# Moving the high-half copy of a turned tile behind the block in each slot, its low half behind the state steps, and the bias seed one slot ahead

### What is the reference?

```python
x = x + L0(x)     # reaction-diffusion step: neighbours in both directions
x = x + L1(x)     # relu(x @ Wd + bd) @ Wu + bu + x, then a layer norm; weights picked per layer
x = x + L2(x)     # the same form, with other weights
h = gelu(x @ W1 + b1); h = ln(h, g1, be1)            # 512 -> 2048
phi = ln(h @ W2 + b2, g2, be2)                       # 2048 -> 512
for l in range(16):
    s = (1 - a[l]) * s + a[l] * phi[l]
    if (l + 1) % 4 == 0:                             # "mix" layers
        s = ln(gelu(concat([s, ckpt]) @ Wt + bt), gt, bet)
    s_list.append(s)
x = x + stack(s_list)
```

### What was edited?

In ScalarE's program of a slot, the block's three passes (`hidden`) come first, then the seed, now for block g + 2 and no longer for g + 1, then the high halves of turned tiles (`turn`, called by a helper that is renamed), then all other events, as before. In VectorE's program the low halves of turned tiles (`turn`) move from ahead of the events (the state tile's steps, the stencil, the weights' low halves) to behind them, still ahead of `adapted`, the first part of an adapter's layer norm.

```diff
@@ ScalarE
             for g in sorted(SLOT):
-                if 0 <= g + 1 < NQ and is_seeded(g + 1):
-                    seed(g + 1)
-                for e in SLOT[g]:
-                    early(e)
                 if 0 <= g < NQ:
                     hidden(g)
+                if 0 <= g + 2 < NQ and is_seeded(g + 2):
+                    seed(g + 2)
+                for e in SLOT[g]:
+                    halve(e)
                 for e in SLOT[g]:
                     event(e)
@@ VectorE
                 for e in SLOT.get(g - 1, ()):
                     bottleneck(e)
-                for e in SLOT[g]:
-                    turn(e)
                 for e in SLOT.get(g - 1, ()):
                     if e[0] in ("CW",):
                         event(e)
                 for e in SLOT[g]:
                     if e[0] not in ("CW",):
                         event(e)
+                for e in SLOT[g]:
+                    turn(e)
                 for e in SLOT[g]:
                     adapted(e)
```

More of the change, by code:

```diff
@@ L840, in turn, with halve @@
                 copy(hl[:, i % 2, 0], turn_src(t, m, j), thi_done)
-            def early(e):
+            def halve(e):
                 if e[0] == "T":
```

### What did one profiled run look like?

How to read it: one execution, slowest core, us unless ns; L and a number is a source line. 1 busy time by engine, 2 the same in 40 slices (tenths; PEclk the granted TensorE clock), 3 DMA queues, 4 the chain that set the end, 5 groups by cost and what they waited for, 6 DMA issues and landing times.

```text
span 1776.2 us, 25759 instructions
## 1 busy us (share of the span) xinstructions
PE 1654.6 (93%) x7522; PEld 738.3 (42%) x7522; DVE 1314.3 (74%) x2017; ACT 933.3 (53%) x2079; POOL 857.0 (48%) x1087
## 2 busy tenths in 40 slices
PE   3879899899999999999899999999999998999997
PEld 1334344344444444444344444444444443444443
DVE  7897778687776868687775877878677786877433
ACT  4544444465555555555565555646555455555541
POOL 2444556464444646455452655546454464644112
PEclk8989999999999999999999999999999999999999
DMA  9154564877555575666556566565757456575422
GB/s 308 49 136 102 97 140 107 192 136 159 107 99 124 117 160 114 147 124 113 133 113 143 112 135 127 108 146 127 155 101 161 81 114 146 112 137 107 83 57 50
DMA packets 555267, 221.22 MB, mean 125 GB/s; under 512 B 503490, under 2 KB 520162, under 8 KB 552440
## 3 DMA queue, kind: packets, MB, share of 16 engines
q1 hardware_dynamic: 552576, 212.24, 56.4%
q10 hardware_dynamic: 2552, 7.34, 1.1%
HBM read 80.04 MB, written 16.78 MB: 55 GB/s over the span
## 4 chain that ended last, share of the span: by engine, by line
PE 30%; DVE 24%; issue 13%; POOL 12%; DMA 8%; SPq 6%; ACT 6%; DVEq 0%; POOLq 0%; ACTq 0%
PE phi L1146 11%; PE hp L1131 11%; POOL tiny L585 5%; DMA late<-late 5%; DVE xr L872 4%; PE fp L1220 4%; DVE late L872 4%; DVE tiny L907 3%; DVE y L872 3%; POOL lh L585 2%; POOL xr L585 2%; DVE hl L872 2%; DMA x3t<-hl 2%; SPq L487 2%; DVE la L872 2%
## 5 line engine op out<-in xcount | busy, mean ns | idle before, releaser
L1131 PE MATMUL hp<-w1s,x3t 128*128 128x512 f16 x3072 | 709.4, 381 | 16.3 <-ACT hp L710 16.2
L1146 PE MATMUL phi<-w2s,late 128*128 128x512 f16 x3072 | 714.3, 383 | 4.8 <-DVE w2s L872 4.8
L585 POOL TENSOR_TENSOR tiny<-tiny 128x1 f32<-128x1 f32 x544 | 263.5, 484 | 674.0 <-DVE tiny L876 434.8
L1131 PEld LDWEIGHTS hp<-w1s,x3t 128*128 128x128 f16 x3072 | 301.0, 98 | 384.7 <-issue 29.3
L1146 PEld LDWEIGHTS phi<-w2s,late 128*128 128x128 f16 x3072 | 302.8, 99 | 375.7 <-issue 19.7
L872 DVE SCALAR_TENSOR_TENSOR late<-hp,late 128x512 f16<-128x512 f32 x256 | 174.6, 682 | 166.0 <-ACT late L724 166.0
L718 ACT ACTIVATE hp<-hp 128x512 f32<-128x512 f32 x256 | 148.6, 581 | 217.9 <-PE hp L1131 217.6
L710 ACT ACTIVATE hl<-xr 128x512 f16<-128x512 f32 x120 | 75.5, 629 | 294.3 <-DVE xr L872 286.7
L710 ACT ACTIVATE late<-hp 128x512 f16<-128x512 f32 x256 | 152.8, 597 | 138.7 <-DMA late<-late 132.3
L872 DVE SCALAR_TENSOR_TENSOR xr<-y,tiny,xr 128x512 f32<-128x512 f32 x128 | 171.7, 1341 | 20.9 <-issue 18.8
L724 ACT ACTIVATE late<-hp 128x512 f16<-128x512 f32 x256 | 151.6, 592 | 0.0
(11 more groups left out here) (140 smaller groups left out, 1673.6 us busy)
## 6 DMA issues: line engine op xcount, KB each, us to landing
xin<-in_x SPq DMA_DIRECT2D x16, 1024.0 KB
out<-xr SPq DMA_DIRECT2D x48, 256.0 KB, 3.0
wraw<-in_L_cond_W SPq DMA_DIRECT2D x32, 256.0 KB, 3.2
xin<-in_x SPq DMA_DIRECT2D x32, 252.0 KB
wraw<-in_L_cond_down_w SPq DMA_DIRECT2D x16, 256.0 KB, 2.9
wraw<-in_L_cond_up_w SPq DMA_DIRECT2D x16, 256.0 KB, 3.3
vec<-in_L_cond_ln_g SPq DMA_DIRECT2D x16, 256.0 KB, 3.9
vec<-in_L_cond_ln_b SPq DMA_DIRECT2D x16, 256.0 KB, 5.3
```

Source lines behind the costliest of these rows:

```text
L585: pool.tensor_tensor(out_, a, b, op).then_inc(done, 1)
L1131: last = pe.matmul(h, x3t[:, u, k, j * P:(j + 1) * P], w1s[:, v, k, cols], start=False, stop=(k == NT - 1 and u == 1), skip_group_check=is ...
L1146: last = pe.matmul(phi[:, n % 2], ht[:, q % 4, u, k], w2s[:, v, NT * fc + k], start=(fc == 0 and k == 0 and t == 0), stop=(fc == FB - 1 an ...
```

### What were the times without the change?

| | before |
|---|---|
| time, median of 2 runs | 1775.8 us (1774.88 to 1776.71) |
| the profiled execution: time, span | 1778.0 us, 1776.2 us |
| PE busy | 1654.6 us, 93% |
| DVE busy | 1314.3 us, 74% |
| ACT busy | 933.3 us, 53% |
| POOL busy | 857.0 us, 48% |
| mean granted TensorE clock | 0.976 |
| DVE idle ahead of `hl`, ended by ACT `hl` | 138.4 us, 130 times |
| ACT idle ahead of `hl`, ended by DVE `xr` | 286.7 us, 85 times |

### Did it help?

The kernel now needs 3.2% more time.

The change made the kernel slower: 1834.13 us (median of 2 runs, 1831.65 to 1836.62) against 1775.8 us. The ratio is 1.0325, with an interval of 1.0293 to 1.0357.

A forecast was written before the change was run, and what follows sets the result against it. The prediction took TensorE to bound the kernel, so only its waits could change. Its terms, -12 (seed) + 8 (late tiles) - 3 (VectorE's order) = -7 us, gave 1769 us, between 1751 and 1789.

The forecast's parts named there:

- What bounds the kernel: TensorE, busy 384.29 us of a steady 400 us; the change can only win its waits or make new ones.
- The late tiles are hidden, except in the first layers: +8 us: Turned tiles' later high halves mostly hidden; first layers' wait for ft grows about 3 us at some three places, 8 us.
- The seed: -12 us: TensorE's wait for the seed, 16.2 us in 9 waits: about 12 us gone with the seed ahead of ScalarE's events.
- VectorE's order: -3 us: VectorE does state steps where it waited for the high half; may take 3 us from 19.1 us of zs waits.
- The strongest way to the other side: VectorE, held until ScalarE passes block, falls behind: 45 us over 15 layers, 1809 us; slower by over 2% had 0.06.

### Why was the prediction wrong?

The main cause of the measured outcome is the place of the high halves on ScalarE, behind the block's three passes. With that alone undone the changed kernel took 1778.07 us, 0.9998 of the kernel before, where the change in full took 1834.13 us, 1.0325. TensorE then waited 35.6 us for turned tiles and not 66.6.

**What bounds the kernel.** That TensorE bounds it was right. That the change acts only through its waits was right but for the clock: the waits grew by 41.9 us for `ft` and 14.2 us for `zs`, 16.2 us of waits for the seed went, and the matmuls behind `ft` took 16.9 us longer.

**The late tiles are hidden, except in the first layers: +8 us. This is the step that failed.** From one slot it took the block's passes as lasting 1.9 us and a norm's first step as starting some 3 us later, and held that a distance of two slots and VectorE's free time hide this. But the passes wait themselves: ScalarE stood 258.8 us in them until a transpose freed the buffer (132.3 before) and 403.7 us for TensorE's matmuls of the block (217.6 before). VectorE stood 226.4 us at low halves until the high half came, where it stood 22.4 us with the high halves alone put back. The waits for `ft` before 400 us, in the first layers, grew by 5.4 us, near what was forecast; those between 400 and 1600 us, which were taken as hidden, grew from 10.3 us in 6 places to 42.4 us in 14 (18.0 us with the high halves put back). Eight of the 14 lie at the first adapter's bottleneck matmuls and take 3.57 to 5.26 us each. At one of these, in the middle of the run, the high halves of the two last tiles came 5.8 and 2.5 us later against TensorE's block, the transposes 3.1 and 2.2 us later, and the matmuls 2.0 us later. This place had no slack to begin with, as TensorE already waited there for 2.64 us. The first of the two tiles sets the time there: SyncE issues transposes and loads in order, and the second transpose went out 3.3 us after its tile was ready.

**The clock** was not in the sum at all. Twelve matmuls that take 2.75 us took 5.28 us after a wait of 3.75 us, at a granted clock of 0.50. That is 2.5 us on top of the wait; over the run the matmuls behind `ft` took 16.9 us more.

**The seed: -12 us.** The wait itself went as was said, from 16.2 us to none. The gain did not follow. With the seed moved alone the kernel took 1783.22 us, a ratio of 1.0030: a wait of 2.07 us at the seed turned into one of 1.95 us for the weights' low half one group later, since both hung on the same late ScalarE. In that run the waits for the weights' low half grew by 10.6 us and those for `ft` by 5.7. Behind the block, where it waits for VectorE, the seed also holds up the high halves, which costs some 1.2% of the time.

**VectorE's order: -3 us.** With this part alone the kernel took 1773.61 us against 1778.27 us beside it, a ratio of 0.9966 (interval 0.9949 to 0.9983), some 6 us less. The sign was right and the size a little low, but not for the reason given, so this is in part luck: the waits for `zs` fell only from 19.1 to 17.3 us. The wait for the seed fell from 16.2 to 5.5 us, while that for `ft` rose from 24.7 to 35.5. Beside the moved high halves the same part is worth much more: without it that kernel took 1921.82 us, because the weights' low half then stood behind VectorE's wait for the high half, and TensorE waited 128.4 us for it.

**The strongest way to the other side** was named as VectorE held until ScalarE has passed the block, 3 us at one group in each of 15 layers, 1809 us. Something near it happened, and it was given too small a chance. VectorE was held, 226.4 us instead of 138.4, and at the tile that set the time of the matmuls followed above VectorE was late without waiting just then. The price was a wait of 3.57 to 5.26 us in eight layers between 400 and 1600 us and, on top, the slower clock, and the time came out above these 1809 us.

**A rule that bears on all of it**: the Trainium skill, "PSUM — Partial Sum Buffer", section "Engine vs sequencer instructions", says that the queues of ScalarE and VectorE are strict first in, first out. The run with VectorE's order undone agrees: a high half that needs nothing from the block started only behind a pass of the block that had waited 5.23 us, and VectorE waited 6.68 us for it.

### What carries over to other kernels?

On an engine that takes its instructions in order, put a short step that feeds a long chain (a copy, then another engine, then a transpose, then a matmul) ahead of work that may wait itself, even if it then stands idle for a while: with 253.3 us of such idle time on ScalarE the kernel took 1778.07 us, and with 16.3 us of it 1834.13 us. Judge the distance to a use not by slots but by the wait that the use has already: where TensorE waits today, no later start is hidden, and where the granted clock falls after a wait, the wait is paid twice. Look at the queue that issues the DMAs as at an engine: a late tile there holds back the next ones. When a wait is to be removed, look for the next instruction that hangs on the same late engine; it may take the wait over whole.

### What did the hardware show unexpectedly?

A short wait was not always followed by slow matmuls. In the kernel before a group of twelve took 2.75 us after a wait of 2.64 us and 4.44 us after one of 2.05 us, at a mean granted clock of 0.60; in the changed kernel 5.28 us followed waits of 3.75 and 3.86 us, but 4.32 us one of 3.57 us. So the length of the wait right before it does not by itself tell what a group will take.
